# Four passes of layer 0 first and the rest between those of layer 1, with raw weights landing inside the split tile and layer 0's sums in one VectorE instruction

## The chip, the cores and the metric

One Trainium2 chip, 8 cores. Each core computes 64 of the 512 rows of the batch with the same program and no exchange between cores. The metric is the time on the device of the slowest core, in microseconds (us).

## The reference, cut to what matters

A recommender tower: 39 embedding fields of 32 values, three layers that multiply the fields with a hidden state pair by pair and mix the products by a weight matrix, then two dense layers.

```python
e = jnp.stack([tbl_0[ids[:, 0]], ..., tbl_38[ids[:, 38]]], axis=1)      # (512, 39, 32)
...
for i in range(3):                                   # x = e, hidden = e at first
    z = jnp.einsum('bmd,bnd->bmnd', x, hidden).reshape(B, -1, D)
    cur = jnp.einsum('bcd,co->bod', z, Ws[i]) + bs[i][None, :, None]    # 200 outputs
    cur = jax.nn.relu(cur)
    if i != 2:
        hidden, direct = (cur[:, :100, :], cur[:, 100:, :])
    else:
        direct = cur
    finals.append(direct)
z = jnp.sum(jnp.concatenate(finals, axis=1), axis=-1)                   # (512, 400)
h = jnp.maximum(jnp.concatenate([z, dense_ctx], axis=1) @ W_top1 + b_top1, 0.0)
...
```

## The kernel before

**Chunks and passes.** A core's 64 rows are 8 chunks of 8 rows, so 256 (row, value) pairs each. One layer on one chunk is a pass; `PASSES` lists the 24 of them, and pass (1,3) below is layer 1 on chunk 3. Before, layer 0 runs on all chunks, then layer 1, then layer 2. A pass of layer 1 or 2 reads the hidden state that the pass of the layer below left in DRAM for the same chunk.

**Units.** The pairs of fields and hidden rows of a pass fill 7 tiles of 117 partitions in layer 0 (each pair of fields once, the two weights of a pair folded into one) and 31 tiles of up to 128 partitions in layers 1 and 2. A pass is cut into units of up to 7 tiles: layer 0 has one, layers 1 and 2 have five of 7, 6, 7, 6 and 5 tiles (`layer_units`); passes 0, 1 and the last have a unit more (`HALVED`). Units are numbered through the whole program; `k` is such a number.

**What each engine does for a unit.** VectorE multiplies (`make_products`: `z`), ScalarE rounds the product to the matmul's format (`make_hi`: `z_hi`), VectorE takes the rest (`make_lo`: `z_lo`), TensorE multiplies `z_hi` with both halves of the split weights (400 columns) and `z_lo` with the high half (200 columns) (`mix_unit`). There are three slots of `z`, `z_hi` and `z_lo`, so VectorE may start product `k` when TensorE has finished unit `k - 3`. On VectorE the order is product `k + 1`, then rest `k`.

**What ends a pass.** ScalarE copies the pass's sums out of PSUM (`copy_mix`), GpSimd adds the part of the low weights to that of the high ones (`add_cross`: `copied`), and TensorE transposes the result back (`turn`), which it does behind the first unit of the next pass. From `TURNED_AFTER` = 3 units on, ScalarE applies bias and ReLU (`activate`) and stores the hidden half (`store_hidden`, one unit later). The direct half is summed over 32 values into `mixed`: in layers 1 and 2 by ScalarE's accumulator, in layer 0 by GpSimd in five halving steps (`sum_direct`). A bank of PSUM is taken again three passes later, once its results are read.

**Loads.** The queue SP issues nearly all transfers in one order: the gathered embeddings of a chunk go to DRAM (`store_x`), are loaded from there in the shape of a layer 0 pass (`factors`, `other`: 936 KB), or in that of a grid pass of layers 1 and 2 (2.66 MB in five transfers). GpSimd issues the gathers. The weights of a layer are cut into one piece for each unit; a piece is loaded raw, rounded by ScalarE (`split_hi`) and its rest taken by VectorE or GpSimd (`split_lo`). Before, raw pieces of layers 0 and 1 have tiles of their own, and those of layer 2 go one after another through a single tile, `late_raw`, each a pass later than the one before (`LATE_PASS`: passes (1,2) to (1,6)).

## Time and profile before

| | us |
|---|---|
| median of 3 runs (437.2 to 440.05) | 438.57 |
| the profiled execution | 436.5 |
| its span, on core 6, the slowest | 434.7 |
| the other cores' spans | 422.8 to 432.2 |
| first matmul of the span | 21.26 |
| first matmul of layer 1 | 90.04 |
| first matmul of layer 2 | 266.15 |
| last matmul of layer 2's units | 418.0 |

The profiled execution is 2.1 us under the median, and its span 1.8 us under its own time. In the rows below, PE is TensorE, PEld its weight loads, DVE is VectorE, ACT ScalarE, POOL GpSimd, and SPq the issue queue SP. An instruction's busy time overlaps the next one's start a little, so the distance from start to start is what it takes of its engine. A granted clock of 1.00 is TensorE's upper level.

### The profile page before, as it was taken

The numbers are of one execution on the slowest core, as the hardware profiler recorded it, in microseconds if no ns is written. First come the engines' busy times: TensorE is split into PE (matmuls) and PEld (weight loads), VectorE is DVE, ScalarE is ACT, GpSimd is POOL, SyncE is SP. The second block draws the span as 40 slices with busy tenths as digits, with TensorE's granted clock in tenths as the row PEclk, the third lists the DMA queues.
The fourth block names the chain that finished last, engine by engine and source line by source line (L and its number), as shares of the span: only waits on it lengthen the run. The fifth ranks groups of instructions, "written<-read, shape, count | busy, mean of one in ns | idle before, by whom it ended". The sixth has DMA issues, their size and how long they took to land.

```text
span 434.7 us, 6039 instructions; the slowest of 8 cores (422.8 to 434.7 us)
## 1 busy us (share of the span) xinstructions
PE 366.3 (84%) x2406; PEld 359.4 (83%) x2406; DVE 351.1 (81%) x195; ACT 226.7 (52%) x510; POOL 145.3 (33%) x99
## 2 busy tenths in 40 slices
PE   0087669579689898979877999999999999999992
PEld 0077659579689898979877999999999999999980
DVE  1253768879939999999993999999999999999710
ACT  1133446453443647465564465566766677676620
POOL 4777589981621412131254112020220202112000
PEclk9997887969969999999996999999999999999996
DMA  3776888961928383938370828398383744710000
GB/s 104 181 199 150 227 244 250 244 164 35 241 71 221 96 217 109 224 105 229 94 227 9 237 53 222 107 227 238 83 225 93 186 142 110 209 45 0 2 2 0
DMA packets 23941, 63.27 MB, mean 146 GB/s; under 512 B 7143, under 2 KB 12811, under 8 KB 23809
## 3 DMA queue, kind: packets, MB, share of 16 engines
q1 hardware_dynamic: 20995, 59.90, 52.0%
q10 hardware_dynamic: 2150, 2.67, 2.1%
q0 software_dynamic: 768, 0.32, 0.8%
q8 instruction: 19, 0.31, 0.3%
q14 instruction: 9, 0.07, 0.1%
HBM read 60.70 MB, written 2.17 MB: 145 GB/s over the span
## 4 chain that ended last, share of the span: by engine, by line
PE 56%; POOL 15%; DVE 15%; issue 6%; DMA 4%; ACT 1%; SPq 0%; DVEq 0%; ACTq 0%
PE mix L672 52%; DVE z L604 8%; DVE z_lo L610 6%; POOL activated L441 6%; POOL copied L427 5%; POOL gathered L417 4%; PE mix L690 2%; DMA factors<-x_rows 2%; DMA gathered<-table,table_rows 2%; DMA all_ids<-ids 1%; PE mix L720 1%; ACT copied L492 1%; POOL w_split L450 1%; POOL mixed L444 0%; ACT z_hi L484 0%
## 5 line engine op out<-in xcount | busy, mean ns | idle before, releaser
L672 PE MATMUL mix<-w_split,z_hi 126*128 126x400 f32 (+4 forms) x1166 | 233.7, 352 | 21.3 <-ACT z_hi L484 21.3
L672 PEld LDWEIGHTS mix<-w_split,z_hi 126*128 126x128 f32 (+2 forms) x1166 | 210.0, 198 | 21.7 <-issue 21.2
L604 DVE TENSOR_TENSOR z<-factors,other 126x1792 f32<-126x1792 f32 (+5 forms) x91 | 169.8, 1866 | 48.8 <-DMA factors<-x_rows 25.3
L484 ACT ACTIVATE z_hi<-z 126x1792 fp32r<-126x1792 f32 (+5 forms) x91 | 136.7, 1503 | 109.0 <-DVE z L604 109.0
L610 DVE TENSOR_TENSOR z_lo<-z,z_hi 126x1792 fp32r<-126x1792 f32 (+5 forms) x91 | 182.5, 2007 | 1.6 <-ACT z_hi L484 1.6
L672 PEld LDWEIGHTS mix<-w_split,z_lo 126*128 126x128 f32 (+2 forms) x1104 | 140.3, 197 | 18.2 <-DVE z_lo L610 18.1
L672 PE MATMUL mix<-w_split,z_lo 126*128 126x200 f32 (+2 forms) x1104 | 141.6, 279 | 15.1 <-DVE z_lo L610 15.0
L427 POOL TENSOR_TENSOR copied<-copied 128x400 f32<-128x400 f32 x23 | 58.8, 2554 | 221.6 <-ACT copied L492 221.5
L492 ACT ACTIVATE copied<-mix 128x800 f32<-128x800 f32 (+1 forms) x24 | 19.8, 825 | 57.4 <-PE mix L672 35.2
L529 ACT ACTIVATE mix<-mix,bias 100x32 f32<-100x32 f32 x176 | 45.2, 259 | 0.9 <-PE mix L690 0.6
L690 PE MATMUL mix<-ident,copied 128*100 128x128 f32 x96 | 17.2, 310 | 23.1 <-POOL copied L427 22.9
L529 ACT ACTIVATION_READ_ACCUMULATOR mix<-mix,bias 100x1 f32 x176 | 36.5, 208 | 0.0
L441 POOL TENSOR_TENSOR activated<-activated 100x128 f32<-100x128 f32 (+3 forms) x32 | 34.9, 1089 | 4.8 <-ACT activated L496 2.9
L690 PEld LDWEIGHTS mix<-ident,copied 128*100 128x100 f32 x96 | 11.5, 144 | 24.3 <-POOL copied L427 20.9
L417 POOL DMA_INDIRECT gathered<-table,table_rows x24 | 27.9, 1161 | 7.2 <-issue 6.9
L450 POOL TENSOR_TENSOR w_split<-late_raw,w_split 126x1400 fp32r<-126x1400 f32 (+2 forms) x5 | 16.0, 3196 | 16.7 <-ACT w_split L477 16.7
L496 ACT ACTIVATE activated<-mix,bias 100x256 f32<-100x256 f32 (+1 forms) x26 | 10.9, 457 | 13.8 <-PE mix L690 13.7
L477 ACT ACTIVATE w_split<-raw 126x1400 fp32r<-126x1400 f32 (+4 forms) x7 | 7.7, 1099 | 11.1 <-DVE raw L579 11.1
L579 DVE TENSOR_TENSOR raw<-raw,mirror 117x800 f32<-117x800 f32 (+1 forms) x2 | 1.8, 889 | 11.7 <-DMA mirror<-w_mirror 11.7
L585 DVE TENSOR_TENSOR w_split<-raw,w_split 126x1400 fp32r<-126x1400 f32 (+3 forms) x5 | 6.6, 1315 | 1.7 <-ACT w_split L477 1.7
L477 ACT ACTIVATE w_split<-late_raw 126x1400 fp32r<-126x1400 f32 (+2 forms) x5 | 6.1, 1223 | 0.0
L628 DVE TENSOR_SCALAR activated<-mix,bias 100x128 f32<-100x128 f32 x2 | 0.6, 348 | 6.4 <-PE mix L690 6.4
(20 smaller groups left out, 25.8 us busy)
## 6 DMA issues: line engine op xcount, KB each, us to landing
factors<-x_rows SPq DMA_DIRECT2D x16, 882.0 KB
factors<-x_rows SPq DMA_DIRECT2D x16, 756.0 KB
factors<-x_rows SPq DMA_DIRECT2D x16, 640.0 KB, 12.2
factors<-x_rows SPq DMA_DIRECT2D x6, 819.0 KB
other<-hidden_rows SPq DMA_DIRECT2D x16, 252.0 KB
other<-hidden_rows SPq DMA_DIRECT2D x16, 128.0 KB, 9.7
hidden_rows<-activated ACTq DMA_DIRECT2D x16, 100.0 KB
raw<-w SPq DMA_DIRECT2D x2, 689.1 KB
```

Source lines behind the costliest of these rows:

```text
L417: pool.indirect_dma_start(out=gathered[0:GATHER, c, q, :], out_offset=None, in_=table, in_offset=bass.IndirectOffsetOnAxis(ap=table_rows[0 ...
L427: pool.tensor_tensor(copied[:, :, 0:MIX], copied[:, :, 0:MIX], copied[:, :, MIX:2 * MIX], ALU.add).then_inc(totals_made, 1)
L441: pool.tensor_tensor(sums[:, :, 0:left], sums[:, :, 0:left], sums[:, :, left:2 * left], ALU.add).then_inc(halves_added, 1)
L450: pool.tensor_tensor(split[:, :, 1, :], piece_raw(n), split[:, :, 0, :].bitcast(F32), ALU.subtract).then_inc(w_lo_made[n], 1)
L477: act.activation(piece_weights(n)[:, :, 0, :], piece_raw(n), ACT.Copy).then_inc(w_hi_made[n], 1)
L484: act.activation(z_hi[k % Z_SLOTS][area(k)], z[k % Z_SLOTS][area(k)], ACT.Copy).then_inc(hi_made, 1)
L492: act.activation(copied[:, :, columns], mix[p % BANK_SLOTS][:, :, columns], ACT.Copy).then_inc(passes_copied, 1)
L529: last = act.activation(place, place, ACT.Relu, bias=bias[0:HIDDEN, layer, half:half + 1], accum_out=mixed[0:HIDDEN, part, CHUNK_BATCH * c ...
L604: dve.tensor_tensor(z[k % Z_SLOTS][rows, tiles], factors[slot][rows, i:i + tiles.stop], other[slot][rows, j, :].unsqueeze(1).to_broadcast( ...
L610: dve.tensor_tensor(z_lo[k % Z_SLOTS][area(k)], z[k % Z_SLOTS][area(k)], z_hi[k % Z_SLOTS][area(k)].bitcast(F32), ALU.subtract).then_inc(l ...
L672: mm = pe.matmul(place[:, b, 0:(splits.stop - splits.start) * MIX], part[k % Z_SLOTS][rows, i, P * b:P * (b + 1)], w[layer][rows, first + ...
L690: last = pe.transpose(turned(p)[:, b, P * half:P * (half + 1)], copied[:, b, HIDDEN * half:HIDDEN * (half + 1)], ident[:])
```

## The change

`PASSES` now begins with (0,0) to (0,3), goes on with (1,0), (0,4), (1,1), (0,5), (1,2), (0,6), (1,3), (0,7), then (1,4) to (1,7), and layer 2. Layer 0 gets input slots of its own (`pairs`, `x_own`, five of each). The split tiles are laid out by half first (`[P, 2, tiles, 200]`), and a raw piece lands in the low half's place, where the rest is taken in place. W1's pieces are loaded behind (0,2) and (0,3) and between the first grid pass's transfers, W2's behind the loads of (1,6) and (1,7). `SPLIT_BEHIND` sets their splits: units 3 to 7 for W1, every second unit from the second of (1,6) for W2. Layer 0's sums are one `tensor_reduce` on VectorE, four units behind the pass. GpSimd gathers five chunks ahead of its first addition instead of seven, and `load_hidden` no longer stands first in a grid pass's loads.

```diff
-GATHERED_FIRST = 7
+GATHERED_FIRST = 5
...
-PASSES = [(layer, c) for layer in range(LAYERS) for c in range(CHUNKS)]
+LEAD = 4
+PASSES = [(0, c) for c in range(LEAD)]
+for chunk in range(CHUNKS):
+    PASSES.append((1, chunk))
+    if chunk + LEAD < CHUNKS:
+        PASSES.append((0, chunk + LEAD))
+PASSES += [(2, c) for c in range(CHUNKS)]
...
-DVE_LO_BEHIND = {6: 0, 8: 1, 10: 2}
-POOL_LO_BEHIND = {2: 4, 7: 3}
-LATE_PASS = {FIRST_OF[1] + 2 + n: EARLY_PIECES + n for n in range(LAYER_PIECES)}
+SPLIT_BEHIND = {3 + n: FIRST_PIECE[1] + n for n in range(LAYER_PIECES)}
+SPLIT_BEHIND |= {FIRST_UNIT[PASS_OF[1, CHUNKS - 2]] + 1 + 2 * n: FIRST_PIECE[2] + n for n in range(LAYER_PIECES)}
+LO_BY_DVE = {FIRST_PIECE[1] + 1, FIRST_PIECE[1] + 3}
+W2_BEHIND = {PASS_OF[1, CHUNKS - 2]: (0, 1, 2), PASS_OF[1, CHUNKS - 1]: (3, 4)}
...
+            load_fields(0, 0, 0, UNIT, 0)
+            load_raw(sp, FIRST_PIECE[1] + 2)
+            load_fields(0, 0, UNIT, FIELD_TILES[0] - UNIT, 1)
+            wait_stored(0)
+            load_hidden(0, 0, 0)
+            load_raw(sp, FIRST_PIECE[1] + 3)
+            load_hidden(0, 1, 2)
+            load_fields(0, 1, 0, FIELD_TILES[1], 2)
+            load_raw(sp, FIRST_PIECE[1] + 4)
...
                 make_hi(k)
-                if k in HI_BEHIND:
-                    split_hi(W0_PIECES + HI_BEHIND[k])
-                if k in LATE_AT:
-                    split_hi(LATE_AT[k])
+                if k in SPLIT_BEHIND:
+                    split_hi(SPLIT_BEHIND[k])
...
+            def sum_direct(p):
+                c = PASSES[p][1]
+                dve.wait_ge(passes_activated, p + 1)
+                dve.tensor_reduce(mixed[0:HIDDEN, 0, CHUNK_BATCH * c:CHUNK_BATCH * (c + 1)],
+                                  activated[p % ACTIVATED_SLOTS][0:HIDDEN, 1].rearrange("p (b d) -> p b d", d=DIM),
+                                  axis=AXIS.X, op=ALU.add).then_inc(layer0_summed, 1)
```

ScalarE at the fourth pass of layer 0, before. A name's number is that of its slot; `z_hi2` here belongs to pass (0,3), and `hidden_rows<-activated0` stores the hidden half of chunk 0.

```order
L484 ACTIVATE z_hi2<-z2 117x1792
L517 DMA hidden_rows<-activated0 100x256
L492 ACTIVATE copied<-mix2 128x800
L484 ACTIVATE z_hi0<-z0 117x1792
L477 ACTIVATE w1_split<-raw2 126x7x200
```

The same place in the changed kernel.

```order
L459 ACTIVATE z_hi2<-z2 117x1792
L452 ACTIVATE w1_split<-w1_raw 126x1400
L493 DMA hidden_rows<-activated0 100x256
L467 ACTIVATE copied<-mix2 128x800
L459 ACTIVATE z_hi0<-z0 126x1792
L452 ACTIVATE w1_split<-w1_raw 126x1200
L471 ACTIVATE activated1<-mix1,bias 100x256 x2
```

The store of chunk 0's hidden half now stands behind the split of W1's third piece, and the second activation behind that of the fourth piece.

VectorE where the lead of four passes ends, in the changed kernel.

```order
L592 TENSOR_TENSOR z2<-pairs3,x_own3 117x1792
L606 TENSOR_TENSOR z_lo1<-z1,z_hi1 117x1792
L559 TENSOR_TENSOR w1_split<-w1_raw,w1_split 126x1200
L592 TENSOR_TENSOR z0<-fields0,hidden0 126x1792
L606 TENSOR_TENSOR z_lo2<-z2,z_hi2 117x1792
L600 TENSOR_REDUCE mixed<-activated0 100x8
L592 TENSOR_TENSOR z1<-fields0,hidden0 126x1536
```

And there before, with two more inputs of layer 0.

```order
L604 TENSOR_TENSOR z2<-factors1,other1 117x1792
L610 TENSOR_TENSOR z_lo1<-z1,z_hi1 117x1792
L604 TENSOR_TENSOR z0<-factors0,other0 117x1792
L610 TENSOR_TENSOR z_lo2<-z2,z_hi2 117x1792
L604 TENSOR_TENSOR z1<-factors1,other1 117x1792
```

The rest of pass (0,3), `z_lo2`, stands behind the first product of (1,0), which needs the stored hidden half, where a product of layer 0 stood.

VectorE at the end of a pass of layer 1 before, from the product of its fifth unit (128x1280) on.

```order
L604 TENSOR_TENSOR z1<-factors1,other1 128x1280
L610 TENSOR_TENSOR z_lo0<-z0,z_hi0 126x1536
L604 TENSOR_TENSOR z2<-factors0,other0 126x1792
L610 TENSOR_TENSOR z_lo1<-z1,z_hi1 128x1280
L604 TENSOR_TENSOR z0<-factors0,other0 126x1536
L610 TENSOR_TENSOR z_lo2<-z2,z_hi2 126x1792
L604 TENSOR_TENSOR z1<-factors0,other0 126x1792
```

The same place after, at the end of pass (1,1), with (0,5) behind it.

```order
L592 TENSOR_TENSOR z1<-fields1,hidden1 128x1280
L606 TENSOR_TENSOR z_lo0<-z0,z_hi0 126x1536
L600 TENSOR_REDUCE mixed<-activated1 100x8
L592 TENSOR_TENSOR z2<-pairs0,x_own0 117x1792
L606 TENSOR_TENSOR z_lo1<-z1,z_hi1 128x1280
L592 TENSOR_TENSOR z0<-fields0,hidden0 126x1792
L606 TENSOR_TENSOR z_lo2<-z2,z_hi2 117x1792
L592 TENSOR_TENSOR z1<-fields0,hidden0 126x1536
```

Behind the end of such a pass the second product is now one of 1792 elements where it had 1536, and a reduction stands two instructions ahead of it.

GpSimd in layer 1 before: from the addition of pass (1,1) on.

```order
L427 TENSOR_TENSOR copied<-copied 128x2x200
L450 TENSOR_TENSOR w2_split<-late_raw,w2_split 126x6x200
L427 TENSOR_TENSOR copied<-copied 128x2x200
L450 TENSOR_TENSOR w2_split<-late_raw,w2_split 126x7x200
L427 TENSOR_TENSOR copied<-copied 128x2x200
L450 TENSOR_TENSOR w2_split<-late_raw,w2_split 126x6x200
L427 TENSOR_TENSOR copied<-copied 128x2x200
L450 TENSOR_TENSOR w2_split<-late_raw,w2_split 128x5x200
```

And after, at passes (1,6) and (1,7).

```order
L427 TENSOR_TENSOR copied<-copied 128x2x200 x10
L432 TENSOR_TENSOR w2_split<-w2_raw,w2_split 126x1400
L432 TENSOR_TENSOR w2_split<-w2_raw,w2_split 126x1200
L427 TENSOR_TENSOR copied<-copied 128x2x200
L432 TENSOR_TENSOR w2_split<-w2_raw,w2_split 126x1400
L432 TENSOR_TENSOR w2_split<-w2_raw,w2_split 126x1200
L432 TENSOR_TENSOR w2_split<-w2_raw,w2_split 128x1000
```

The five splits of W2 stood one to a pass and now stand two in (1,6) and three in (1,7).

## Rows read from the trace of the kernel before

**Rows 1.** Stretches of core 6: us, busy time by engine, granted clock, DMA share, GB/s.

```profile
21.26:90.04 68.78, 49.27 (x253) 46.68 (x253) 46.58 (x26) 28.95 (x33) 56.41 (x47) 0.82 0.82 219
90.04:266.15 176.11, 157.65 (x1027) 155.50 (x1025) 155.97 (x80) 92.49 (x177) 53.60 (x29) 0.95 0.55 148
266.15:418.00 151.85, 151.85 (x1091) 151.85 (x1089) 141.66 (x80) 98.96 (x290) 21.97 (x8) 1.00 0.49 125
```

**Rows 2.** TensorE in layer 2, one pass: start us, us, instructions.

```profile
266.15 2.73 PE L672 MATMUL mix<-w_split,z_hi 126*128 126x400 f32 x14
...
270.61 2.43 PE L672 MATMUL mix<-w_split,z_hi 126*128 126x400 f32 x12
...
284.79 1.45 PE L672 MATMUL mix<-w_split,z_hi 126*128 126x400 f32 x7
```

**Rows 3.** TensorE in layer 1: its first unit, and passes (1,5) and (1,6).

```profile
90.04 5.01 PE L672 MATMUL mix<-w_split,z_hi 126*128 126x400 f32 x14
...
200.19 2.74 PE L672 MATMUL mix<-w_split,z_hi 126*128 126x400 f32 x14
...
220.89 2.73 PE L672 MATMUL mix<-w_split,z_hi 126*128 126x400 f32 x14
...
230.87 1.09 PE L690 MATMUL mix<-ident,copied 128*100 128x128 f32 x4 [5.70 <-POOL copied L427]
...
247.48 0.91 PE L672 MATMUL mix<-w_split,z_hi 126*128 126x400 f32 x4
```

**Rows 4.** VectorE around the start of the pass of group 2.

```profile
256.49 1.48 DVE L604 TENSOR_TENSOR z<-factors,other 128x1280 f32<-128x1280 f32 x1
...
259.93 2.03 DVE L604 TENSOR_TENSOR z<-factors,other 126x1792 f32<-126x1792 f32 x1 [0.29 <-PE mix L672]
...
263.47 1.76 DVE L604 TENSOR_TENSOR z<-factors,other 126x1536 f32<-126x1536 f32 x1
265.15 2.02 DVE L610 TENSOR_TENSOR z_lo<-z,z_hi 126x1792 fp32r<-126x1792 f32 x1
267.08 2.02 DVE L604 TENSOR_TENSOR z<-factors,other 126x1792 f32<-126x1792 f32 x1
269.02 2.60 DVE L610 TENSOR_TENSOR z_lo<-z,z_hi 126x1536 fp32r<-126x1536 f32 x1
```

**Rows 5.** GpSimd in layer 1: three additions and a split of W2.

```profile
201.31 1.64 POOL L427 TENSOR_TENSOR copied<-copied 128x400 f32<-128x400 f32 x1 [11.17 <-ACT copied L492]
207.74 3.08 POOL L450 TENSOR_TENSOR w_split<-late_raw,w_split 126x1200 fp32r<-126x1200 f32 x1 [4.79 <-ACT w_split L477]
222.01 8.80 POOL L427 TENSOR_TENSOR copied<-copied 128x400 f32<-128x400 f32 x1 [11.19 <-ACT copied L492]
...
248.60 2.75 POOL L427 TENSOR_TENSOR copied<-copied 128x400 f32<-128x400 f32 x1 [15.52 <-ACT copied L492]
```

**Rows 6.** VectorE beside those of group 5.

```profile
208.09 4.61 DVE L610 TENSOR_TENSOR z_lo<-z,z_hi 126x1792 fp32r<-126x1792 f32 x1
...
227.91 2.01 DVE L610 TENSOR_TENSOR z_lo<-z,z_hi 126x1792 fp32r<-126x1792 f32 x1
```

**Rows 7.** Core 2, an addition and the VectorE product started after it.

```profile
250.93 8.21 POOL L427 TENSOR_TENSOR copied<-copied 128x400 f32<-128x400 f32 x1 [17.05 <-ACT copied L492]
250.97 2.01 DVE L604 TENSOR_TENSOR z<-factors,other 126x1792 f32<-126x1792 f32 x1
```

**Rows 8.** Two stretches of the first 79 us; the columns are those of group 1.

```profile
19.00:34.00 15.00, 10.86 (x43) 10.50 (x44) 8.02 (x8) 5.34 (x6) 11.68 (x11) 0.89 0.65 172
...
50.00:64.00 14.00, 11.10 (x67) 10.25 (x66) 9.06 (x6) 7.68 (x9) 9.36 (x7) 0.87 0.84 225
```

**Rows 9.** The issue queue SP: an x store and what waits for it.

```profile
48.73 1.59 SPq L292 DMA_DIRECT2D x_rows<-gathered  x2
...
59.38 0.82 SPq L322 DMA_DIRECT2D other<-x_rows  x1
```

**Rows 10.** Groups by form: the one sum taken by a single VectorE instruction.

```profile
L634 DVE TENSOR_REDUCE mixed<-activated 100x16 f32<-100x512 f32 x1 | 0.7, 686 | 0.1
```

More of the change, by code:

```diff
@@ L204, in tower @@
         gathered = sb(whole, "gathered", [P, CHUNKS, GATHERS, DIM])
-        factors = [sb(whole, f"factors{s}", [P, sum(FIELD_TILES), CHUNK]) for s in range(INPUT_SLOTS)]
-        other = [sb(whole, f"other{s}", [P, sum(HIDDEN_TILES), CHUNK]) for s in range(INPUT_SLOTS)]
+        fields = [sb(whole, f"fields{s}", [P, sum(FIELD_TILES), CHUNK]) for s in range(GRID_SLOTS)]
+        hidden = [sb(whole, f"hidden{s}", [P, sum(HIDDEN_TILES), CHUNK]) for s in range(GRID_SLOTS)]
         with ExitStack() as place:
@@ new lines, in load_hidden @@
+            def load_hidden(g, grid, part):
+                p, slot = GRID_PASSES[g], g % GRID_SLOTS
+                layer, c = PASSES[p]
+                start = GRID_HIDDEN[0] * grid
+                rows = hidden_rows[layer - 1, c, start:start + GRID_HIDDEN[grid]]
+                rows = rows.rearrange("(l j) s -> l (j s)", j=HIDDEN_TILES[grid])
+                place = HIDDEN_TILES[0] * grid
+                sp.dma_start(hidden[slot][0:ROWS[grid], place:place + HIDDEN_TILES[grid]].rearrange("p j s -> p (j s)"),
+                             rows.unsqueeze(1).to_broadcast([LANES[grid], GROUPS[grid], HIDDEN_TILES[grid] * CHUNK])
+                             ).then_inc(grid_loaded[slot][part], 16)
@@ L664, in mix_unit @@
                 if p == LAST:
[L665 removed]
+                    parts = [(hi_made, z_hi, [LO]), (hi_made, z_hi, [HI]), (lo_made, z_lo, [HI])]
                 else:
[L667 to L668 removed]
+                    parts = [(hi_made, z_hi, [LO, HI]), (lo_made, z_lo, [HI])]
+                for n, (made, part, halves) in enumerate(parts):
                     pe.wait_ge(made, k + 1)
@@ L671, in mix_unit @@
                         for b in range(BLOCKS):
-                            mm = pe.matmul(place[:, b, 0:(splits.stop - splits.start) * MIX],
+                            mm = pe.matmul(place[:, b, 0:len(halves) * MIX],
                                            part[k % Z_SLOTS][rows, i, P * b:P * (b + 1)],
-                                           w[layer][rows, first + i, splits, :].rearrange("p c n -> p (c n)"),
+                                           w[layer][rows, halves[0]:halves[-1] + 1, first + i, :],
                                            start=(first + i == 0 and n == 0),
```

324 lines of the change are left out of this document (149 added, 175 removed).

## The prediction

> **What bounds the kernel now.** Read the stretches first [rows 1]. From 266.15 us on, in layer 2, TensorE is busy for the whole 151.85 us at the upper clock: nothing but less matmul work helps there, and the change takes none away. Ahead of it lie two stretches that are not full. In the first (21.26 to 90.04, all of layer 0) TensorE is busy for 49 of 69 us at a mean clock of 0.82, while DMA moves 219 GB/s at a share of 0.82: inputs bound it. In the second (90.04 to 266.15, layer 1) TensorE lacks 18 us and DMA is at 0.55.
>
> How much there is to gain follows from one full pass of layer 2 [rows 2]: from start to start 18.64 us, its first unit with the transposition behind it 4.46 us. A pass of layer 0 is one such unit, so all eight need 35.7 us where the stretch has 68.8. Layer 1 needs 8 x 18.64 = 149.1 where it has 176.1. So 33 us are lost in layer 0 and 27 in layer 1.
>
> The timeline of layer 1 shows what the 27 are [rows 3]. Pass (1,5) takes 20.7 us, and its neighbours with a split of W2 are like it. Pass (1,6) takes 26.6, 8.0 too much: TensorE stands 5.7 us for the transposition, and what follows runs slower. The wait is for an addition of 8.80 us on GpSimd [rows 5]. In a full pass the same addition takes 2.75, elsewhere 1.64. VectorE's rows say why [rows 6]: through those 8.8 us its products and rests run back to back at their usual 2.01 us, and GpSimd ends 0.9 us after VectorE has run out of free slots (227.91 + 2.01 = 229.92). Where GpSimd gets its turn, it is VectorE's next instruction that is stretched, by some 0.9 us (2.60 at 269.02 for the 1.76 that 1536 elements take at 263.47 [rows 4]), and a split stretches it from 2.01 to 4.61 [rows 5, 6]. I call the first case a starved addition. Over the eight cores' timelines there are 13 of 8.2 to 8.8 us, all around layer 1, one or two on each core, and two on the slowest one.
>
> The Trainium skill (SBUF — State Buffer, the diagram's notes) calls the port pair that VectorE and GpSimd share an exclusive lock, held for the whole instruction of whoever starts first. The stretched rows agree with it; the 8.80 us spans four VectorE instructions, which is more than one instruction's hold.
>
> **The change, part by part.**
>
> *The lead.* Layer 1 can begin after four passes. What must have landed for it, behind the first chunk's inputs, is on the SP queue: three more chunks (0.96 MB each by their shapes, with their stores 3.1), W1's first three pieces (2.0) and the first fields (0.9), about 6.0 MB from 19 us on. At 172 GB/s for the first 15 us and 225 after that [rows 8] this is 2.6 + 3.4 MB, so it lands near 34 + 15 = 49; at 250 GB/s it would be 47.5. I take 48. Then comes a chain that did not exist: ScalarE rounds the third piece (1.4 us) and only then issues the store of chunk 0's hidden half, SP waits for it and issues the hidden load, VectorE makes the first product of (1,0) and only behind it the rest of (0,3). TensorE needs that rest before it can go on. A store with the load behind it is bounded by the issue times (under 2 us together) and by the store that waited from 50.3 to 59.4 behind a full queue [rows 9], so twice 9. The queue has little left at that moment, so I take 5 us for both. Product and rest take 1.93 each [rows 4], the matmuls of the rest 3 at a lowered clock. 48 + 1.4 + 5 + 3.9 + 3 = 61: (1,0) starts near 61 instead of 90.04. Four passes of layer 0 are then still to come, 4 x 4.46 = 17.8. Gain 90.0 - 61 - 17.8 = **11.2 us**; with store and load at their upper bound it would be nothing.
>
> *Interleaving.* VectorE decides whether a pass of layer 0 costs only TensorE's 4.46. From start to start a product or rest takes 1.93 (1792), 1.68 (1536) and 1.40 (1280) us [rows 4], so a grid pass 17.2 and a layer 0 pass 3.9. The addition adds that 0.9 a pass, less what overlaps, 0.85. The new reduction has half the elements of the one row there is, 0.69 us for 512 [rows 10], so between 0.34 and 0.69; I take 0.4. A pair is 17.2 + 3.9 + 0.4 + 1.7 = 23.2 on VectorE and 18.64 + 4.46 = 23.1 on TensorE: a tie. Cost 0.1 x 4 = **0.4 us**. DMA moves 3.6 MB a pair, 16 us at 225 GB/s: hidden.
>
> *GpSimd's sums gone.* Its five steps a pass end with layer 0, inside the input-bound stretch, and additions queued behind them. With the inputs late anyway the removal is worth nothing beyond the lead's sum. Fewer gathers ahead of the first addition: the same.
>
> *W2's splits.* Five splits stretch VectorE by 2.6 us for 1200 elements [rows 5, 6], by size 3.0 for 1400 and 2.2 for 1000, 13.4 in all. Before, a pass with one took about 2.0 too much (20.7 against 18.64 [rows 2, 3]), four passes so 8.2, and the fifth fell into a standstill. Now two lie in (1,6) and three in (1,7): VectorE needs 18.1 + 5.6 = 23.7 and 18.1 + 7.8 = 25.9, together 12.3 over TensorE's 18.64 each. Cost 12.3 - 8.2 = **4.1 us**. W2's loads stand behind those of (1,6), issued some 20 us ahead of the first split, and need 14: hidden.
>
> *The new layout of the split tiles.* The weights' 400 columns are now two runs of 200. No row has such an operand. The tile of 200 columns in one run and that of 400 bound it: nothing, or at worst two short matmuls in place of a long one. I take nothing, since each run is as long as the short form's.
>
> *The starved additions.* I leave their number on the slowest core at two: 0.
>
> Sum: -11.2 + 0.4 + 4.1 = -6.7. The profiled execution of 436.5 becomes 429.8. It lies 2.1 under the median of the runs, so the forecast is 429.8 + 2.1, near **432 us**, 1.5% under 438.57. A measurement here tells about 1% from no change.
>
> **The rivals.**
>
> *More starved additions (slower).* In a full pass VectorE starts its product 0.18 us ahead of the addition (267.08; 248.60 follows its product as closely), the addition wins the next boundary, behind the product. Where the addition asks during a rest with a product next, it can lose: core 2 lost 0.04 us ahead of the product [rows 7], others 0.6 ahead [rows 5, 6]; of 28 that asked some 0.65 us ahead 11 lost. Behind the end of (1,0) to (1,3) the product that stood at 263.47 now has 1792 elements, 0.25 us more [rows 4]. So the product at 267.08 comes at 267.33, and the addition at 267.26 asks 0.07 us ahead of it, like core 2's. If those four are lost, each costs 8 us [rows 3]. It decides from the first additional one on: one gives 440, two to four 448 to 464. Against it: a tie in pace shifts VectorE later, towards 0.4 us ahead, where five of five won.
>
> *The lead stalls on the chain.* The store lands behind the queue, ACT waits for pieces in the order of the loads, and (1,0) starts near 68: gain 4, so 439.
>
> *Fewer starved additions.* With no split in (1,1) to (1,5) VectorE is not late there, and the slowest core has one or none: 432 - 8 = 424, or 416. A rule would bring this too: if a GpSimd instruction waited only for the VectorE instruction that it meets, no addition would take over 3 us, and both of the slowest core's standstills go. The lock rule named above reads so; 13 additions of this trace are against it.
>
> **How the numbers follow.** Forecast case (two on the slowest core, lead as worked out) 0.37, 427 to 437. Fewer starved 0.17, 414 to 427. Lead stalls 0.10, 437 to 443. One more 0.12, 440. Two or more additional 0.24, 446 to 464. Over 1% faster means under 434.2: 0.17 and most of the forecast case, 0.52. Within 1% up to 443: 0.22. Slower 0.26. The range that leaves out the far ends is 421 to 450.
>
> **What would show it.** In the changed kernel's trace: the first 400-column matmuls of (1,0) at 58 to 64 us; ahead of them TensorE standing for `z_lo` of (0,3), and VectorE for the hidden load. Interleaved pairs of 23.1 to 23.5 us. Passes (1,6) and (1,7) of about 24 and 26. No GpSimd step on `activated`. Layer 2's passes still 18.64; if they are longer, the layout costs. Additions over 8 us counted on each core: more than two on the slowest and the first rival holds. The prediction is wrong if (1,0) starts after 68, if pairs take over 25, or if the starved additions are more than two or none.

## The result and the profile after

The changed kernel takes 447.38 us (median of 5 runs, 447.24 to 451.01) where the kernel before took 440.05 in runs beside it (median of 5, 437.2 to 441.31). The ratio is 1.0205, 95% interval 1.0151 to 1.0259. Ratios, here and below, leave out executions in which the cores of one die ran at a lower clock or the time was over 1.5% above the fastest, so they are not quotients of the medians. It is 2% slower; 1.5% faster was forecast.

The profiled execution took 447.32 us. Its slowest core is core 7 with a span of 445.3; the others have 433.3 to 444.4. Three stretches of core 7 in its first 79 us, the first of them one of [rows 8] (columns as in [rows 1]):

```profile
19.00:34.00 15.00, 7.84 (x39) 7.52 (x40) 7.45 (x7) 4.42 (x5) 4.91 (x5) 1.00 0.43 117
34.00:50.00 16.00, 8.89 (x37) 7.72 (x35) 2.89 (x2) 2.96 (x2) 6.50 (x5) 0.70 0.64 187
...
64.00:79.00 15.00, 4.12 (x19) 4.11 (x20) 10.73 (x6) 3.52 (x4) 6.24 (x5) 0.51 0.64 152
```

The first line is the surprise. From 19 to 34 us DMA moves 117 GB/s at a share of 0.43, where the same 15 us carried 172 at 0.65 before [rows 8]. The DMA engines, which bounded layer 0 before [rows 1], now stand idle over half of this stretch.

TensorE at the end of the lead (start us, us, what ended the idle time before):

```profile
74.88 3.31 PE L666 MATMUL mix<-w_split,z_lo 117*128 117x200 f32 x14 [12.52 <-DVE z_lo L606]
...
78.69 4.03 PE L666 MATMUL mix<-w_split,z_hi 126*128 126x400 f32 x14
```

Pass (1,0) starts at 78.69 on this core, and between 66.92 and 77.15 on the other seven. The forecast was 61.

TensorE's transpositions. One stands behind the first unit of the pass that follows the one it closes, so the distances give the pace of the passes. Core 7 after, from that of (0,3) to that of the second pass of layer 2:

```profile
84.63 0.65 PE L684 MATMUL mix<-ident,copied 128*100 128x128 f32 x4 [0.37 <-POOL copied L427]
107.69 1.09 PE L684 MATMUL mix<-ident,copied 128*100 128x128 f32 x4 [4.21 <-POOL copied L427]
114.30 0.60 PE L684 MATMUL mix<-ident,copied 128*100 128x128 f32 x4
...
137.49 0.60 PE L684 MATMUL mix<-ident,copied 128*100 128x128 f32 x4
159.95 1.09 PE L684 MATMUL mix<-ident,copied 128*100 128x128 f32 x4 [3.66 <-POOL copied L427]
166.07 0.60 PE L684 MATMUL mix<-ident,copied 128*100 128x128 f32 x4
...
189.26 0.63 PE L684 MATMUL mix<-ident,copied 128*100 128x128 f32 x4
...
226.61 0.60 PE L684 MATMUL mix<-ident,copied 128*100 128x128 f32 x4
250.34 0.60 PE L684 MATMUL mix<-ident,copied 128*100 128x128 f32 x4
274.74 0.60 PE L684 MATMUL mix<-ident,copied 128*100 128x128 f32 x4
299.19 1.09 PE L684 MATMUL mix<-ident,copied 128*100 128x128 f32 x4 [5.41 <-POOL copied L427]
319.76 0.60 PE L684 MATMUL mix<-ident,copied 128*100 128x128 f32 x4
```

A pair of a grid pass and a layer 0 pass takes 137.49 - 114.30 = 23.2 us, and again 189.26 - 166.07 = 23.2. The other two take 29.7 (84.63 to 114.30) and 28.6 (137.49 to 166.07): in each TensorE stands for GpSimd's addition. It stands a third time in layer 2, for the addition of (2,0), where core 6 before never did. (Before, cores 1 and 2 stood once behind the first unit of layer 2, for the addition of (1,7).) Passes (1,6) and (1,7), with W2's splits, take 23.7 and 24.4.

The same instruction before, core 6, from (0,7)'s to (1,7)'s; that of (1,5) stands in [rows 3]:

```profile
96.65 0.60 PE L690 MATMUL mix<-ident,copied 128*100 128x128 f32 x4
121.45 1.09 PE L690 MATMUL mix<-ident,copied 128*100 128x128 f32 x4 [5.71 <-POOL copied L427]
142.26 0.60 PE L690 MATMUL mix<-ident,copied 128*100 128x128 f32 x4
...
204.31 0.60 PE L690 MATMUL mix<-ident,copied 128*100 128x128 f32 x4
...
251.59 0.60 PE L690 MATMUL mix<-ident,copied 128*100 128x128 f32 x4
270.25 0.60 PE L690 MATMUL mix<-ident,copied 128*100 128x128 f32 x4
```

Before, the pass with the first starved addition and the one behind it (96.65 to 142.26) take 45.6 us, 8.3 more than two full ones; (1,5), from 204.31 to 230.87, takes 7.9 more than one. Three passes with a split (142.26 to 204.31) and a fourth (230.87 to 251.59) take 8.2 more than four.

With both sets the difference of the two spans, 445.3 - 434.7 = 10.6 us, can be laid out. "Too much" is over 18.65 a grid pass and 4.46 a layer 0 pass.

| part | before, core 6 | after, core 7 | difference | forecast |
|---|---|---|---|---|
| start of (1,0), and the layer 0 passes still to come | 90.0 | 78.7 + 17.8 = 96.5 | +6.5 | -11.2 |
| (1,0)'s first unit and the transposition behind it, too much | 2.2 | 1.5 | -0.7 | 0 |
| two undisturbed pairs, too much | 0 | 0.2 | +0.2 | +0.4 for four |
| four and two passes with splits of W2, too much | 8.2 | 10.8 | +2.6 | +4.1 |
| passes with a starved addition, too much | 8.3 + 7.9 = 16.2 | 6.6 + 5.5 + 7.7 = 19.8 | +3.6 | 0 |
| behind the last pass's transposition | 16.1 | 14.4 | -1.7 | 0 |

The differences add up to 10.5. The lead carries most of the result, a third starved addition and the splits the rest. Two of core 7's additions, one that VectorE held up for 4.5 us at the start of (1,0) and the one in layer 2:

```profile
80.05 4.53 POOL L427 TENSOR_TENSOR copied<-copied 128x400 f32<-128x400 f32 x1 [9.06 <-ACT copied L467]
...
290.62 8.52 POOL L427 TENSOR_TENSOR copied<-copied 128x400 f32<-128x400 f32 x1 [16.74 <-ACT copied L467]
```

**Why the lead is late.** The issue queue SP of core 7 (start us, us, instruction, its source, number):

```profile
16.61 1.10 SPq L287 DMA_DIRECT2D x_rows<-gathered  x2
22.37 0.82 SPq L313 DMA_DIRECT2D x_own<-x_rows  x1
...
24.90 1.32 SPq L287 DMA_DIRECT2D x_rows<-gathered  x2
30.66 0.82 SPq L313 DMA_DIRECT2D x_own<-x_rows  x1
...
33.00 1.59 SPq L287 DMA_DIRECT2D x_rows<-gathered  x2
42.09 0.83 SPq L313 DMA_DIRECT2D x_own<-x_rows  x1
...
63.44 0.79 SPq L331 DMA_DIRECT2D hidden<-hidden_rows  x1
```

Each `store_x` of a chunk (L287) is followed directly by the load of the same chunk (L313), and the load must wait until the store has landed. SP stands from 17.7 to 22.4, from 26.2 to 30.7 and from 34.6 to 42.1: 4.7, 4.4 and 7.5 us in which it adds nothing to the queues. VectorE's products show it, each waiting for its `pairs`:

```profile
29.31 1.22 DVE L592 TENSOR_TENSOR z<-pairs,x_own 117x1024 f32<-117x1024 f32 x1 [4.94 <-DMA pairs<-x_rows]
...
39.36 2.03 DVE L592 TENSOR_TENSOR z<-pairs,x_own 117x1792 f32<-117x1792 f32 x1 [5.95 <-DMA pairs<-x_rows]
...
50.33 2.02 DVE L592 TENSOR_TENSOR z<-pairs,x_own 117x1792 f32<-117x1792 f32 x1 [8.08 <-DMA pairs<-x_rows]
...
68.27 4.62 DVE L592 TENSOR_TENSOR z<-fields,hidden 126x1792 f32<-126x1792 f32 x1 [11.79 <-DMA hidden<-hidden_rows]
```

The fourth pass's product is made at 50.33, the third piece of W1 has landed at 60.9, and the store of chunk 0's hidden half is issued at that moment (ScalarE, 60.94). Its load follows at 63.44 and the product of (1,0) at 68.27. That product takes 4.62 us: GpSimd has begun the rest of a weight piece at 67.86, which ends at 71.00, and the product ends 1.9 us behind it.

### The profile page after: what moved, and what is told of

Same layout as the page of the kernel before. It is cut to its first block, busy times and chain, and to the rows that moved or that the text cites. A ratio compares the mean times of both kernels' runs of the same rounds, so it can differ in the third digit from the quotient of the medians.

```text
span 444.4 us, 5986 instructions; the slowest of 8 cores (433.3 to 445.3 us)
## 1 busy us (share of the span) xinstructions
PE 365.9 (82%) x2406; PEld 359.8 (81%) x2406; DVE 350.9 (79%) x202; ACT 225.9 (51%) x510; POOL 120.9 (27%) x60
## 4 chain that ended last, share of the span: by engine, by line
PE 63%; DMA 12%; DVE 10%; POOL 6%; issue 4%; SPq 3%; ACT 1%; DVEq 0%; ACTq 0%
PE mix L666 60%; POOL copied L427 6%; DVE z_lo L606 5%; DMA x_rows<-gathered 5%; DVE z L592 4%; DMA w_raw<-w 3%; PE mix L684 3%; DMA gathered<-table,table_rows 1%; SPq L321 1%; DMA hidden_rows<-activated 1%; ACT copied L467 1%; DMA hidden<-hidden_rows 1%; DMA all_ids<-ids 1%; SPq L313 1%; PE mix L714 0%
## 5 line engine op out<-in xcount | busy, mean ns | idle before, releaser
L606 DVE TENSOR_TENSOR z_lo<-z,z_hi 126x1792 fp32r<-126x1792 f32 (+5 forms) x91 | 178.2, 1960 | 8.6 <-ACT z_hi L459 8.6
L592 DVE TENSOR_TENSOR z<-fields,hidden 126x1792 f32<-126x1792 f32 (+3 forms) x81 | 156.9, 1937 | 28.9 <-PE mix L666 17.1
L666 PEld LDWEIGHTS mix<-w_split,z_lo 126*128 126x128 f32 (+2 forms) x1104 | 140.4, 197 | 34.3 <-DVE z_lo L606 34.3
L427 POOL TENSOR_TENSOR copied<-copied 128x400 f32<-128x400 f32 x23 | 65.0, 2826 | 263.6 <-ACT copied L467 263.6
L467 ACT ACTIVATE copied<-mix 128x800 f32<-128x800 f32 (+1 forms) x24 | 19.8, 825 | 54.6 <-PE mix L666 34.4
L592 DVE TENSOR_TENSOR z<-pairs,x_own 117x1792 f32<-117x1792 f32 (+2 forms) x10 | 16.4, 1647 | 28.8 <-DMA pairs<-x_rows 27.1
L432 POOL TENSOR_TENSOR w_split<-w_raw,w_split 126x1400 fp32r<-126x1400 f32 (+2 forms) x8 | 30.9, 3865 | 17.1 <-ACT w_split L452 17.0
L417 POOL DMA_INDIRECT gathered<-table,table_rows x24 | 24.7, 1030 | 6.3 <-issue 5.9
L452 ACT ACTIVATE w_split<-w_raw 126x1400 fp32r<-126x1400 f32 (+4 forms) x12 | 13.9, 1156 | 22.5 <-DMA w_raw<-w 17.7
L684 PEld LDWEIGHTS mix<-ident,copied 128*100 128x100 f32 x96 | 11.0, 139 | 15.5 <-POOL copied L427 15.2
L554 DVE TENSOR_TENSOR w_raw<-w_raw,mirror 117x800 f32<-117x800 f32 (+1 forms) x2 | 1.8, 882 | 7.5 <-DMA mirror<-w_mirror 7.5
L559 DVE TENSOR_TENSOR w_split<-w_raw,w_split 126x1200 fp32r<-126x1200 f32 (+2 forms) x4 | 4.6, 1142 | 1.7 <-ACT w_split L452 1.7
```

The source lines that it names most:

```text
L417: pool.indirect_dma_start(out=gathered[0:GATHER, c, q, :], out_offset=None, in_=table, in_offset=bass.IndirectOffsetOnAxis(ap=table_rows[0 ...
L427: pool.tensor_tensor(copied[:, :, 0:MIX], copied[:, :, 0:MIX], copied[:, :, MIX:2 * MIX], ALU.add).then_inc(totals_made, 1)
L432: pool.tensor_tensor(piece_half(n, LO), piece_raw(n), piece_half(n, HI).bitcast(F32), ALU.subtract).then_inc(w_lo_made[n], 1)
L452: act.activation(piece_half(n, HI), piece_raw(n), ACT.Copy).then_inc(w_hi_made[n], 1)
L467: act.activation(copied[:, :, columns], mix[p % BANK_SLOTS][:, :, columns], ACT.Copy).then_inc(passes_copied, 1)
L592: dve.tensor_tensor(z[k % Z_SLOTS][rows, tiles], many, one.unsqueeze(1).to_broadcast([rows.stop, tiles.stop, CHUNK]), ALU.mult).then_inc(p ...
```

## The experiments

The reading after the result was: the lead is late because SP waits for each x store with little queued behind it; and each starved addition costs some 6 to 8 us. Against the first stands: the bytes that must have landed, and the round trip of the hidden half through DRAM, decide, and the order of the stores only shows in the idle times. Against the second: an addition that is freed only uncovers the next wait, VectorE being as busy as TensorE.

**1. The x store one chunk ahead of its load.**

```diff
-            store_x(1)
-            load_pairs(1)
-            for c in range(2, LEAD):
-                store_x(c)
+            store_x(1)
+            for c in range(1, LEAD):
+                store_x(c + 1)
                 load_pairs(c)
...
                 if layer == 0:
-                    store_x(c)
+                    if c + 1 < CHUNKS:
+                        store_x(c + 1)
                     load_pairs(c)
```

> The changed kernel with each chunk's x store issued one chunk ahead of its load, as before the change; nothing else differs. Theory A, the lead is late because SP waits for a store's landing (4.4 to 7.8 us each in the changed trace) with nothing queued behind it: the product of (0,3) starts near 40 us instead of 50.3, the first matmuls of (1,0) near 68 instead of 78.7, and the time is about 437, 10 under the changed kernel's 447.4. Theory B, the lead is late because of the bytes that have to land, whatever their order: the product of (0,3) moves by less than 3 us, the time stays above 444.

Measured: 441.18 us, ratio to before 1.0056 (1.0003 to 1.0109). That is 6.2 us under the changed kernel. SP on its slowest core, core 4:

```profile
25.21 1.33 SPq L287 DMA_DIRECT2D x_rows<-gathered  x2
26.59 0.82 SPq L313 DMA_DIRECT2D x_own<-x_rows  x1
...
32.11 0.83 SPq L313 DMA_DIRECT2D x_own<-x_rows  x1
...
57.16 0.79 SPq L331 DMA_DIRECT2D hidden<-hidden_rows  x1
```

The store of 25.21 now has until 32.11 to land, with the loads of 26.59 and after in the queue meanwhile. DMA in 19 to 34 us is back at the rate of before, and the next stretch is fuller than the same one before (198 GB/s at 0.74):

```profile
19.00:34.00 15.00, 7.83 (x31) 7.50 (x32) 7.58 (x7) 3.62 (x4) 5.69 (x5) 0.86 0.67 173
34.00:50.00 16.00, 10.53 (x56) 10.00 (x54) 8.58 (x5) 7.42 (x9) 9.60 (x6) 0.82 0.91 240
```

The product of (0,3) comes at 43.46 instead of 50.33, and (1,0) starts at 71.45 on the latest core instead of 78.69. So 6 to 7 us of the late lead are the order of the stores. The rest is not: the third piece of W1 lands at 53.6 and the product of (1,0) comes at 62.84, so (1,0) is still 10 us behind the forecast.

**2. ScalarE's splits behind activation and hidden store.** In the changed kernel the hidden store stands behind a split that waits for its piece.

```diff
-                if k in SPLIT_BEHIND:
-                    split_hi(SPLIT_BEHIND[k])
                 for distance in range(TURNED_AFTER
...
+                if k in SPLIT_BEHIND:
+                    split_hi(SPLIT_BEHIND[k])
                 if ends_pass(k - 1):
                     copy_mix(UNITS[k - 1][0])
```

> The changed kernel with ScalarE's split of a weight piece moved behind the activation and the store of the hidden half in its row. Theory A: the store of chunk 0's hidden half is then issued at about 58 instead of 60.9 us, (1,0) starts some 3 us earlier, the time is about 444.5. If the split and its wait for a transfer were the main cause of the late lead, the gain would be 8 us or more, so 439. Were the late hidden load without weight (DMA late anyway), nothing.

Measured: 446.12 us, 1.0157 (1.0106 to 1.0208). It is 1.3 us under the changed kernel, with intervals that overlap: inconclusive. The trace says where the gain goes. The store is issued at 54.39 (core 7) instead of 60.94, but its load only at 61.20 and the product at 66.31: of 6.5 us ahead 2.0 are left.

**3. Both together**, the edits of 1 and 2 and nothing else.

> The changed kernel with both repairs of the lead: the x stores one chunk ahead, and ScalarE's splits of weights behind the activation and the store of the hidden half. Theory: with the x stores ahead the inputs of (0,3) are there at 43 us, but the store of chunk 0's hidden half is issued at 53.6, behind the wait for W1's third piece; free of it, it goes out near 48, and (1,0) starts 5 us earlier than with the x stores alone. Time about 436. If the hidden load then waits for the queue of fields and weights, the gain over the 441 of the x stores alone is under 2 us.

Measured: 440.34 us, 1.0067 (1.0026 to 1.0108). No gain over the first alone. ScalarE's queue, SP and VectorE on core 1:

```profile
47.98 0.29 ACTq L494 DMA_DIRECT2D hidden_rows<-activated  x1
```

```profile
56.31 0.79 SPq L331 DMA_DIRECT2D hidden<-hidden_rows  x1
```

```profile
62.79 3.85 DVE L593 TENSOR_TENSOR z<-fields,hidden 126x1792 f32<-126x1792 f32 x1 [12.34 <-DMA hidden<-hidden_rows]
```

The store is issued 5.6 us ahead of that of the first experiment (53.63), and the load stands 8.3 us behind it. In the first experiment the load stood 3.5 us behind, in the changed kernel 2.5. A store that is issued while fields and weights are queued lands with them. The product comes at 62.8 in both. In both it is the hidden load that VectorE waits for. In the third experiment DMA moves 170 GB/s from 52 to 56 us and 15 from 56 to 60, so the queued bytes have landed by about 56, and behind them come 6.5 us from the issue of the load to the product. My reading is that these bytes set when the store lands and the round trip adds its own time, the second reading's share of the late lead.

**4. The additions by VectorE.** From (1,0) on, VectorE adds, between a product and a rest; nothing else is changed.

```diff
             for k in range(len(UNITS)):
...
                 if ends_pass(k - 1):
-                    add_cross(UNITS[k - 1][0])
+                    if UNITS[k - 1][0] < LEAD:
+                        add_cross(UNITS[k - 1][0])
...
                     make_products(k + 1)
+                if ends_pass(k - 2) and UNITS[k - 2][0] >= LEAD:
+                    add_cross(UNITS[k - 2][0])
                 make_lo(k)
```

> The changed kernel with the addition behind each pass from (1,0) on taken by VectorE, between the product and the rest of the second unit behind the pass, instead of GpSimd. Theory of the starved additions: the three waits of TensorE for the transposition (4.2, 3.7 and 5.4 us in the changed trace) go, with the lowered clock behind them some 17 us in all, and about 430 is left. If those waits only take up slack that VectorE lacks anyway (it is at a tie with TensorE), the time falls by less than 6, to above 441. If VectorE now becomes the bound of all passes it rises.

Measured: 429.07 us, 0.9775 (0.9732 to 0.9818), 18.3 us under the changed kernel. The three passes with a starved addition had 19.8 us too much. The slowest core, core 1, has two waits of TensorE ahead of a transposition, from (1,0) to the end of layer 1, that are over 1 us. One is 1.03 us at 82.96, for the addition of (0,3), which GpSimd still makes. The other is this one:

```profile
238.88 1.09 PE L692 MATMUL mix<-ident,copied 128*100 128x128 f32 x4 [3.52 <-DVE copied L599]
```

It is the one for the addition of (1,6), where VectorE is behind with the splits (my reading). The addition itself takes VectorE half a microsecond:

```profile
101.14 0.57 DVE L599 TENSOR_TENSOR copied<-copied 128x400 f32<-128x400 f32 x1
101.63 2.02 DVE L612 TENSOR_TENSOR z_lo<-z,z_hi 126x1792 fp32r<-126x1792 f32 x1
```

From start to start 0.49 us, less than the 0.85 by which GpSimd's addition stretched VectorE. From (1,0)'s first matmul to the transposition of (0,4) this core takes 29.3 us, where core 7 of the changed kernel took 35.6. No other wait takes the place of those that are gone.

**5. The same in the kernel before**, for layers 1 and 2.

```diff
             for p in range(LAST):
-                add_cross(p)
+                if p < CHUNKS:
+                    add_cross(p)
...
                     make_products(k + 1)
+                if ends_pass(k - 2) and UNITS[k - 2][0] >= CHUNKS:
+                    add_cross(UNITS[k - 2][0])
                 make_lo(k)
```

> The kernel before the change with the addition behind each pass of layers 1 and 2 taken by VectorE instead of GpSimd; the order of passes is the old one. If a starved addition costs what its passes show (8 us each, two on the slowest core), the time is about 423, 16 under the 439. If VectorE only uses the standstill to catch up, it is above 433. The lead theory says nothing here, since the old order keeps its lead.

Measured: 421.38 us, 0.9646 (0.9580 to 0.9712), 15.2 us under before's 436.54. So the kernel before paid for starved additions too, 15 against 18 us. The difference, 3 us, would be this cause's share of the slowdown of 7 us. The intervals of the ratios are 2 to 3 us to each side, so these runs alone don't tell it from nothing; the traces' +3.6 us points the same way.

**6. The new sums alone, in the kernel before.** GpSimd's five halving steps a pass become one reduction on VectorE.

```diff
-                if p >= 1 and p <= CHUNKS:
-                    sum_direct(p - 1)
...
                 make_lo(k)
+                if ends_pass(k - TURNED_AFTER - 1) and PASSES[UNITS[k - TURNED_AFTER - 1][0]][0] == 0:
+                    sum_direct(UNITS[k - TURNED_AFTER - 1][0])
```

> The kernel before the change with one part of the change alone: layer 0's sums in one VectorE instruction a pass instead of five GpSimd steps. Theory: layer 0 waits for its inputs, so the time stays within 2 us of 439. If GpSimd's steps did hold up the additions and so TensorE in layer 0, it falls by 4 us or more.

Measured: 437.62 us, 1.0020 (0.9974 to 1.0065). No difference in time, as the prediction had it. Each of the new reductions of 256 elements takes VectorE 0.41 us. The traces show that two effects may hide in this zero. Layer 1 starts at 80.1 to 84.7 us on the eight cores, beside 83.1 to 90.0 in the kernel before (82.2 to 86.4 in experiment 5 and 84.1 to 88.8 in experiment 9, whose layer 0 is that of before). And from 88 us on 17 additions are starved, where there were 13. No run separates the two.

**7. W2's rests by VectorE.** In the changed kernel the five rests of W2 move from GpSimd to VectorE.

```diff
-LO_BY_DVE = {FIRST_PIECE[1] + 1, FIRST_PIECE[1] + 3}
+LO_BY_DVE = {FIRST_PIECE[1] + 1, FIRST_PIECE[1] + 3} | {FIRST_PIECE[2] + n for n in range(LAYER_PIECES)}
```

> The changed kernel with the five rests of W2's pieces taken by VectorE itself instead of GpSimd. If a GpSimd split costs VectorE what its rows show (stretches of 2.2 to 3.0 us against 1.2 to 1.7 us for the instruction itself), passes (1,6) and (1,7) take 18.1 plus 3.2 and plus 4.4 us instead of 23.7 and 24.4, 4 us less together, and the time is about 443. If starved splits and additions around them weigh more, the standstill in (2,0) goes too and the time is about 437. If the two passes are bound by loads of W2, nothing changes.

Measured: 448.36 us, 1.0241 (1.0191 to 1.0291). The gain of 4 us that was expected did not come. All eight cores show this in (1,6) (core 6; GpSimd, VectorE, TensorE):

```profile
241.10 12.14 POOL L427 TENSOR_TENSOR copied<-copied 128x400 f32<-128x400 f32 x1 [16.88 <-ACT copied L467]
```

```profile
240.29 2.02 DVE L606 TENSOR_TENSOR z_lo<-z,z_hi 126x1792 fp32r<-126x1792 f32 x1
242.22 1.61 DVE L559 TENSOR_TENSOR w_split<-w_raw,w_split 126x1400 fp32r<-126x1400 f32 x1
...
250.96 1.40 DVE L559 TENSOR_TENSOR w_split<-w_raw,w_split 126x1200 fp32r<-126x1200 f32 x1
```

```profile
253.30 1.09 PE L684 MATMUL mix<-ident,copied 128*100 128x128 f32 x4 [9.05 <-POOL copied L427]
```

The addition asked during a rest, 1.12 us ahead of the split's rest that stands behind it, was passed over, and ran until 253.24, 0.9 us after VectorE had run out of work (250.96 + 1.40). With the rests of W2 in its row VectorE had more to do before that, so the starvation lasted 12.1 us where the longest of the changed kernel lasted 8.5. By the transpositions of core 6, (1,6) takes 28.8 us and (1,7) 20.2, where core 7 of the changed kernel had 23.7 and 24.4: what the edit saves in one pass is lost in the other. With the additions off GpSimd it pays, as experiments 5 and 9 show (421.38 and 415.62 us).

**8. All four edits** (x store ahead, store ahead of the splits, W2's rests and the additions by VectorE).

> The changed kernel with all four edits: x stores one chunk ahead, splits behind the store, W2's rests by VectorE, additions from (1,0) on by VectorE. From the additions alone (429) take off the lead's repair (6 to 11 us) and the cheaper splits of W2 (4 us, now that no addition stands behind a starved split): about 416. If VectorE is the bound from (1,0) on, the parts don't add up and it stays above 422.

Measured: 414.08 us, 0.9468 (0.9405 to 0.9532). Beside it the same remedies, as far as they apply, in the old order:

**9. The kernel before with the additions and W2's rests by VectorE.** The edit of experiment 5, and:

```diff
-                if p + 1 in LATE_PASS:
-                    split_lo(LATE_PASS[p + 1])
...
                     split_lo(W0_PIECES + DVE_LO_BEHIND[k])
+                if k in LATE_AT:
+                    split_lo(LATE_AT[k])
```

> The kernel before the change, in the old order of passes, with the additions of layers 1 and 2 and the rests of W2's pieces taken by VectorE: what the best kernel has, without the new order and its lead. With the additions alone it was 421.4 beside 436.5. The rests of W2 by VectorE cost 1.5 us where GpSimd's cost VectorE 2.6, and layer 1's passes with a split took 20.3 us: 18.9 is expected, 6 us off, so about 415. Then the new order with its repairs (414.1) is worth about 1 us. If the new order is what made the best kernel, this one stays at 420 or above.

Measured: 415.62 us, 0.9467 (0.9398 to 0.9537). These two kernels beat both kernels of the change, and their ratios are the same within their intervals. Once additions and splits are off GpSimd, the new order of the passes is worth nothing that these runs can tell. Its stretch behind (1,7), like that of before, has nothing to give (core 3 of experiment 8):

```profile
62.00:250.00 188.00, 179.44 (x1207) 178.42 (x1208) 184.69 (x120) 111.92 (x201) 9.17 (x3) 0.97 0.69 185
250.00:395.00 145.00, 145.00 (x1038) 145.00 (x1037) 133.90 (x85) 95.21 (x286) 0.00 (x0) 1.00 0.48 125
```

In the first of these VectorE is busy 184.69 of 188 us and TensorE 179.44. I read it that in layer 1 VectorE is the bound now, by a narrow margin; no run tried it.

**10 and 11. The additions later.** The prediction took it that where in VectorE's instruction an addition asks decides whether it is starved. Two kernels shift it: one small memset by GpSimd ahead of it (0.03 us later), and two that are waited for (0.35 us later).

```diff
                 pool.wait_ge(passes_copied, p + 1)
+                for n in range(2):
+                    pool.memset(scratch[:], 0.0).then_inc(lag, 1)
+                    pool.wait_ge(lag, 2 * p + n + 1)
```

> The same with one memset that isn't waited for, so that the addition asks 0.03 to 0.1 us later. The request of the third starved addition then falls where others won (0.30 to 0.32 us ahead in the changed trace), that of the second near 0.2, where nothing was seen. If the outcome is that fine in time, the number of additions over 5 us changes by one or two and the time by 5 to 12 us; if it isn't, it stays at three and 447.

> The changed kernel with two small memsets of a scratch tile on GpSimd, each waited for, between its wait for the copy and the addition, so that every addition asks some 0.3 to 0.4 us later; nothing else differs. In the changed trace an addition that asked while VectorE was at a product was never starved (none of some 80), and the three that were starved asked 0.26 to 0.86 us ahead of a product, at a rest. If the outcome follows from where the request falls, two of the three now fall inside the product (from 0.27 and 0.35 ahead), the number of additions over 5 us falls from three to one or none, and the time to 432 to 440. If it is the state of the two engines that decides (VectorE back to back), they stay and the time is 447 or more. For a starved addition the delay itself costs nothing.

Measured: 450.31 us, 1.0268 (1.0194 to 1.0342), with the one, and 443.65 us, 1.0128 (1.0059 to 1.0196), with the two. The 0.35 us save one of the three: the addition of (1,2), 6.77 us in the changed kernel, takes 2.42 on all cores. Core 1 of that kernel:

```profile
98.09 6.98 POOL L431 TENSOR_TENSOR copied<-copied 128x400 f32<-128x400 f32 x1
...
151.60 2.42 POOL L431 TENSOR_TENSOR copied<-copied 128x400 f32<-128x400 f32 x1
...
283.73 8.18 POOL L431 TENSOR_TENSOR copied<-copied 128x400 f32<-128x400 f32 x1
```

In the changed kernel it asked 0.27 us ahead of the end of a rest; now it starts 0.24 us into the product behind that. That of (1,0) stays starved on four cores (six in the changed kernel), that of (2,0) on all eight, and the time lies between what the two readings gave. So an addition can be saved by shifting it, but no distance tells which: in the changed kernel additions that asked during a rest 0.30 to 0.32 us ahead of the product were let in (8 of 8), those at 0.26 to 0.28 and 0.33 to 0.35 were starved (16 of 16), those at 0.09 to 0.17 let in (18 of 18), and with the one memset 0.30 to 0.32 was starved and 0.27 to 0.28 let in. In the changed kernel and in five of its variants (experiments 1, 2, 3, 7 and the one memset) the outcome goes by the place in the program instead: (1,2) and (2,0) are starved on all cores, at 0.23 to 0.28 and 0.12 to 0.36 us ahead, and (1,1), (1,3) and (0,5) let in on all. In the kernel before it doesn't even repeat over the cores: of 28 additions that asked 0.62 to 0.66 us ahead, 11 were starved.

## Why the prediction was wrong

The measured 447.4 us lies inside the range of 421 to 450, but on the other side of no change. It also lies in the 446 to 464 that the first rival gave to two or more additional starved additions. That is luck: there was one more on the slowest core, and most of the loss came from the lead.

**The lead: -11.2 forecast, +6.5 measured.** This is the step that failed most, by 17.7 us (its terms add up to 61.3, not 61). The prediction let 6.0 MB land at 172 and then 225 GB/s, by 48 us. The third piece landed at 60.9. The first experiment splits the 12.9 us: with the stores ahead it landed at 53.6, so 7.3 us were SP's waits behind the stores, and 5.6 the sum of bytes itself. Not its rate: with 173 GB/s for 15 us and 240 for 16 the first experiment had moved 6.4 MB by 50 us, more than the 6.0 counted, and by 53.6 it had moved 7.2 MB. My reading is that what is queued behind the piece, the second fields' 0.76 MB among it, shares the engines with it; no run tried this. The 172 GB/s was a row of the kernel before, whose SP had the store of the next chunk out before it asked for the load of this one. The diff moved `store_x` behind; the rate was carried over to an order that could not have it. The chain behind was sized too low as well: the trip from issue of the store to the product 7.3 us, where 5 and the split's 1.4 were taken; product and rest 6.6 instead of 3.9, since GpSimd's rest of a piece of W1 ran against the product; the rest's matmuls and the transposition 3.8 instead of 3. 12.9 + 0.9 + 2.7 + 0.8 = 17.3, which with the rounding of 61.3 is the miss.

The second rival named late pieces and a store behind the queue and put (1,0) at 68. Its direction was right; on the slowest core even that was 11 us short, because the wait behind the x stores wasn't among its causes. On core 0 (1,0) did start at 66.92, and its span is 433.3, 12.0 under core 7's where its start is 11.8 ahead. The slowest core decides.

**The starved additions: 0 forecast, +3.6 measured.** "I leave their number on the slowest core at two" failed: six of the eight cores have three and two have two, 22 where there were 13. The first rival, one more or several, is what happened, though not by its mechanism. It held that an addition which asks 0.07 us ahead of the product is starved. Those that asked 0.09 to 0.17 ahead were all let in; starved were the additions of (1,0), (1,2) and (2,0), that of (1,0) at 0.8 ahead. The reason given against that rival, that some 0.4 us ahead is safe, isn't borne out either: none asked at 0.4, and those nearest below, at 0.33 to 0.35, were starved, 8 of 8. The size per addition, 8 us, was right in layer 2 (7.7); beside layer 0 passes it was 6.6 and 5.5. And one addition less is not always 6 us less. On cores 0 and 6, where that of (1,0) was let in, the stretch from (1,0)'s first matmul to the transposition of (0,4) still took 34.3 us, beside 35.6 on core 7. On core 0 GpSimd was at the last rest of W1 there (70.53 to 74.04), a product of VectorE took 4.17 us and TensorE stood 3.48 us for the rest behind it.

The prediction also took it that an addition which asks during a product with a rest behind it wins the next boundary. From 88 us on that held for all 93 of the changed kernel. Before that it failed on six cores: the addition of (0,3) asked 0.05 to 0.06 us into such a product (80.05 on core 7, the product at 79.99), was passed over at the rest behind it, and took 4.5 us. Ten others asked just as close behind the start of a product and were let in. In the second shifted kernel such an addition was passed over even at 0.23 us into the product (core 4, 77.66, 4.35 us), and one at (2,0) on core 1 took 8.18 us, though its start reads that of a product. So this rule is a tendency and nothing more.

**Fewer starved additions.** The third rival, to which a rule of the Trainium skill belonged (SBUF — State Buffer, the diagram's notes: the lock is held for the instruction of whoever starts first), is refuted as a result: more starved additions came, not fewer. The 12.14 us of experiment 7 spans six whole VectorE instructions, where one instruction's hold would be 2.0 us at most.

**W2's splits: +4.1 forecast, +2.6 measured.** Pass (1,6) took 23.7 us as worked out, (1,7) 24.4 instead of 25.9. The 1.5 us are the whole miss of this term.

**Right within their bounds.** Interleaved pairs of 23.2 us (23.2). The sums: no difference in time, perhaps by two effects that cancel (experiment 6), and 0.41 us a reduction (0.4). The layout of the split tiles: full passes of layer 2 run from addition to addition in 18.66 us (18.64 before), so two runs of 200 columns cost nothing that shows:

```profile
335.44 2.74 POOL L427 TENSOR_TENSOR copied<-copied 128x400 f32<-128x400 f32 x1 [15.94 <-ACT copied L467]
354.10 2.74 POOL L427 TENSOR_TENSOR copied<-copied 128x400 f32<-128x400 f32 x1 [15.93 <-ACT copied L467]
```

**What is shown and what is not.** Shown by a run: the order of the x stores costs 6.2 us (experiment 1); an earlier hidden store brings 1.3 and 0.8 us, neither clear of the noise (2, 3); with the additions on VectorE the changed kernel is 18.3 us faster and the kernel before 15.2 (4, 5); the sums alone make no difference in time (6). Taking 6.2 and the difference of 3.1 off 447.4 gives 438.1, within before's medians of 436.5 to 440.1 in the batches: these two causes are as large as the slowdown, though the 3.1 is not clear of the noise by itself. Open is what decides at a boundary of two VectorE instructions whether a waiting GpSimd instruction is let in. The distance in time doesn't. Open, too, are the 5.6 us by which the inputs land late even with the stores ahead.

## What to carry to other kernels

An elementwise step of GpSimd that stands between two stages of TensorE is a risk wherever VectorE runs back to back: it may be held until VectorE runs out of work or comes to a reduction. If VectorE can do it in half a microsecond, it belongs there (3.5% of the kernel before, more than any reordering of passes gave). When a plan moves a DRAM round trip, look at what is queued between the store and its load in the new order; a transfer rate read from the old trace belongs to the old order. And before a reordering is costed, remove the known stalls in both orders: here nothing was left of the gain.

## What the runs showed of the hardware

A starved GpSimd addition lasts as long as VectorE has products and rests to do: 6.8, 7.3, 8.5 and 12.1 us at four places, each ending about 0.9 us behind VectorE's last instruction. A reduction in VectorE's row, which has one input, ends the wait too: the six additions of 4.5 us ended 0.97 to 0.99 us behind the start of one (core 7: reduction at 83.60, end at 84.58). The same addition takes 1.05 us while VectorE is idle. Let in at a boundary it ends 0.98 us behind that boundary, 2.75 us in all where it asked 0.18 us into a product.

The other way round the hold shows as well. In three kernels the product of (1,0) started while GpSimd was at the rest of a weight piece, and took 4.62 us in the changed kernel, 2.80 in experiment 1 and 3.85 in experiment 3. GpSimd's instructions ended at 71.00, 63.76 and 64.74, and each product ended 1.9 us behind that, nearly the 2.0 us that it takes alone: it had done next to nothing before.

A store of 100 x 256 values that was issued when the queued transfers had nearly landed (DMA at 235 GB/s before it, 64 behind it) let its load be issued 2.5 us later, and 8.3 us later when it was issued behind fields and weights, although it has a queue of its own.
